# First operands loaded in parts, weights split by one engine, and two pieces of TensorE's head in another order

**Profiler page.** The page is one execution under the profiler, slowest core; times in us unless marked ns, Lnnn a source line. Parts: engine busy times, 40 slices in busy tenths (PEclk is TensorE's granted clock), DMA queues, the critical chain, the costliest instruction groups (busy, mean ns, idle before and its releaser), DMA issues.

```text
span 2060.2 us, 103914 instructions
## 1 busy us (share of the span) xinstructions
PE 2007.0 (97%) x44544; PEld 1730.3 (84%) x44544; DVE 1563.2 (76%) x1997; ACT 1363.1 (66%) x1855; POOL 1450.7 (70%) x745
## 2 busy tenths in 40 slices
PE   6899999999999999999999999999999999999994
PEld 5788888888888888888888888888888888888883
DVE  4667877877877877777777778778778778778776
ACT  4556666666676676676676666666666666666765
POOL 4566677777677777777777777777767777776764
PEclk9999999999999999999999999999999999999997
DMA  4233333343332442343343333333333334333423
GB/s 116 66 97 87 84 97 97 105 117 92 109 117 86 111 121 84 109 123 86 107 117 94 107 113 98 107 108 93 117 98 103 117 93 108 117 87 112 119 72 129
DMA packets 246424, 212.21 MB, mean 103 GB/s; under 512 B 48768, under 2 KB 180352, under 8 KB 246400
## 3 DMA queue, kind: packets, MB, share of 16 engines
q1 hardware_dynamic: 246400, 211.88, 35.5%
HBM read 111.16 MB, written 33.55 MB: 70 GB/s over the span
## 4 chain that ended last, share of the span: by engine, by line
PE 96%; DVE 1%; issue 1%; POOL 1%; ACT 0%; DMA 0%; ACTq 0%; SPq 0%; POOLq 0%; DVEq 0%
PE proj L286 36%; PE scores L286 35%; PE scores L350 10%; PE att L391 9%; PE att L369 4%; PE proj L369 3%; DMA res<-w_in_t_dram 0%; DVE soft L631 0%; POOL soft L823 0%; POOL res L840 0%; POOL soft L817 0%; DVE top L639 0%; DVE stats L669 0%; DVE o_lo L618 0%; DVE total L643 0%
## 5 line engine op out<-in xcount | busy, mean ns | idle before, releaser
L817 POOL TENSOR_TENSOR soft<-soft,top 128x1024 f32<-128x1024 f32 x256 | 495.2, 1934 | 400.3 <-DVE top L639 400.3
L823 POOL TENSOR_TENSOR soft<-soft,inv_total 128x1024 f32<-128x1024 f32 x256 | 488.3, 1907 | 134.8 <-DVE inv_total L647 134.6
L631 DVE TENSOR_TENSOR soft<-scores,key_neg 128x1024 f32<-128x1024 f32 x256 | 312.2, 1219 | 160.8 <-PE scores L350 155.2
L643 DVE TENSOR_REDUCE total<-soft 128x16 f32<-128x1024 f32 x256 | 312.3, 1220 | 57.0 <-ACT soft L488 43.3
L286 PE MATMUL proj<-ctx_hi,w_in_lo 128*128 128x512 f32 x1024 | 336.7, 410 | 10.7 <-DVE w_in_lo L729 10.7
L484 ACT ACTIVATE softT<-att 128x1024 f32<-128x1024 f32 x128 | 131.2, 1025 | 300.5 <-PE att L369 300.5
L286 PE MATMUL proj<-ctx_lo,w_in_hi 128*128 128x512 f32 x1024 | 322.4, 396 | 1.2 <-issue 1.2
L286 PE MATMUL proj<-ctx_hi,w_in_hi 128*128 128x512 f32 x1024 | 323.1, 397 | 0.0
L639 DVE TENSOR_REDUCE top<-soft 128x16 f32<-128x1024 f32 x256 | 312.4, 1220 | 8.8
L499 ACT ACTIVATE o_hi<-att,bias_in 128x512 fp32r<-128x512 f32 x254 | 161.0, 685 | 207.7 <-PE att L391 207.7
L488 ACT ACTIVATE soft<-soft 128x1024 f32<-128x1024 f32 x256 | 269.9, 1054 | 21.5 <-POOL soft L817 20.9
(11 more groups left out here) (56 smaller groups left out, 3443.6 us busy)
## 6 DMA issues: line engine op xcount, KB each, us to landing
v<-v_new SPq DMA_DIRECT2D x512, 128.0 KB, 2.4
ctx_raw<-ctx_dram SPq DMA_DIRECT2D x64, 512.0 KB, 5.7
mask<-mask_dram SPq DMA_DIRECT2D x128, 256.0 KB, 3.4
x_raw<-x_dram SPq DMA_DIRECT2D x64, 512.0 KB, 4.4
out_dram<-res SPq DMA_DIRECT2D x64, 512.0 KB, 2.7
key_mask<-mask_dram SPq DMA_DIRECT2D x128, 64.0 KB, 3.0
res<-w_in_t_dram SPq DMA_DIRECT2D x2, 768.0 KB, 6.2
res<-w_out_t_dram SPq DMA_DIRECT2D x2, 256.0 KB, 5.3
```

Of the source, the lines that this page charges most:

```text
L631: nc.vector.tensor_tensor(soft[l][:, hf].rearrange("p r c g k -> p r (c g k)"), scores[:, :, hf * cols:(hf + 1) * cols], key_neg[:, hf].re ...
L643: nc.vector.reduce_sum(total[:, l, hf, :], per_softmax(soft[l][:, hf]), AX.X).then_inc(totalled, 1)
L817: nc.gpsimd.tensor_tensor(per_softmax(soft[l][:, hf]), per_softmax(soft[l][:, hf]), top[:, l, hf, :].unsqueeze(2).to_broadcast([P, SOFTMAX ...
L823: nc.gpsimd.tensor_tensor(per_softmax(soft[l][:, hf]), per_softmax(soft[l][:, hf]), inv_total[:, l, hf, :].unsqueeze(2).to_broadcast([P, S ...
```

**Starting point.**

| what | value |
|---|---|
| time, median of 3 runs | 2062.45 us (2062.18 to 2065.03) |
| profiled execution, its own time | 2062.28 us |
| span in the profile | 2060.2 us |
| TensorE (PE) busy | 2007.0 us, 97% |
| VectorE (DVE) busy | 1563.2 us, 76% |
| ScalarE (ACT) busy | 1363.1 us, 66% |
| GpSimd (POOL) busy | 1450.7 us, 70% |
| mean granted TensorE clock | 0.99 |

**Task.**

```python
def layer(x, ctx, masks, W_in, b_in, W_out, b_out):
    q, k, v = (ctx.T @ W.T + b for W, b in split3(W_in, b_in))   # 256 x 256 each
    scores = q @ k.T / sqrt(32) + where(mask > 0, 0, -1e9)       # in each chunk of 64, each head
    out = softmax(scores) @ v
    out = (out @ W_out.T + b_out).T * masks + x
    return (out - mean) * rsqrt(var + 1e-5)                      # over the 2048 tokens
```

**Patch.** The first context block is loaded in two halves and layer 0's input weights in three parts (keys, queries, values). VectorE makes both hi and lo of all weights; ScalarE makes hi of the two context halves, GpSimd their lo. TensorE first multiplies zeros (six products), then makes the first key tile in the order in which its operands are ready. The scores of unit 1 stand ahead of the transposes of unit 0, and block 0's units are written out instead of `pe_block(0)`. In ScalarE's first unit the copy of the next context (hi) comes after the last value store.

```diff
--- before.py
+++ after.py
@@ -135,13 +135,19 @@
                      for l in range(LAYERS)]
 
 
-        w_loaded, bias_loaded = [sem(f"w_loaded{k}") for k in range(4)], sem("bias_loaded")
+
+        first_ctx_loaded = [sem(f"first_ctx_loaded{k}") for k in range(KT)]
+        first_w_loaded = [sem(f"first_w_loaded{what}") for what in range(3)]
+        w_loaded, bias_loaded = [None] + [sem(f"w_loaded{k}") for k in range(1, 4)], sem("bias_loaded")
         ctx_loaded, x_loaded, keymask_loaded = sem("ctx_loaded"), sem("x_loaded"), sem("keymask_loaded")
         mask_loaded = [sem("mask0_loaded"), sem("mask1_loaded")]
         v_moved, out_stored = sem("v_moved"), sem("out_stored")
 
         ident_ready, consts_ready = sem("ident_ready"), sem("consts_ready")
+        first_w_hi_ready, first_w_lo_ready = sem("first_w_hi_ready"), sem("first_w_lo_ready")
+        first_ctx_hi_ready, first_ctx_lo_ready = sem("first_ctx_hi_ready"), sem("first_ctx_lo_ready")
         w_hi_ready, w_lo_ready, bias_q_ready = sem("w_hi_ready"), sem("w_lo_ready"), sem("bias_q_ready")
+        warm_ready = sem("warm_ready")
 
         q_filled, k_filled, v_filled, w_filled = sem("q_filled"), sem("k_filled"), sem("v_filled"), sem("w_filled")
         scores_filled, probsT_filled, att_filled = sem("scores_filled"), sem("probsT_filled"), sem("att_filled")
@@ -242,8 +248,19 @@
                     sp.wait_ge(ctx_lo_ready, r + 3)
                     load_ctx(r + 3)
 
-            load_ctx(0)
-            sp.dma_start(w_in_raw[0], w_in_t[0].rearrange("(k p) n -> p k n", p=P)).then_inc(w_loaded[0], 16)
+            def load_first_ctx(k):
+                sp.dma_start(ctx_raw[:, k], at(ctx_blocks, 0)[:, k]).then_inc(first_ctx_loaded[k], 16)
+
+            def load_first_w(what):
+                cols = slice(what * CH, (what + 1) * CH)
+                sp.dma_start(w_in_raw[0][:, :, cols], w_in_t[0].rearrange("(k p) n -> p k n", p=P)[:, :, cols])\
+                  .then_inc(first_w_loaded[what], 16)
+
+            load_first_w(1)
+            load_first_ctx(0)
+            load_first_ctx(1)
+            load_first_w(0)
+            load_first_w(2)
             for l in range(LAYERS):
                 sp.dma_start(bias_in[:, l], b_in[l]).then_inc(bias_loaded, 16)
                 sp.dma_start(bias_out[:, l], b_out[l]).then_inc(bias_loaded, 16)
@@ -293,6 +310,32 @@
                        [(w[:, k, cols], c[:, k, :]) for w, c in
                         ((w_in_lo[l], ctx_hi), (w_in_hi[l], ctx_lo), (w_in_hi[l], ctx_hi)) for k in range(KT)],
                        filled)
+
+
+            def project_first():
+                cols = slice(KT * P, (KT + 1) * P)
+                hi, lo, dst = w_in_hi[0], w_in_lo[0], proj[:, 0, :]
+                pe.wait_ge(first_w_hi_ready, 1)
+                pe.wait_ge(first_ctx_hi_ready, 1)
+                nc.tensor.matmul(dst, hi[:, 0, cols], ctx_hi[:, 0, :], start=True, stop=False)
+                pe.wait_ge(first_w_lo_ready, 1)
+                nc.tensor.matmul(dst, lo[:, 0, cols], ctx_hi[:, 0, :], start=False, stop=False)
+                pe.wait_ge(ctx_hi_ready, 1)
+                nc.tensor.matmul(dst, hi[:, 1, cols], ctx_hi[:, 1, :], start=False, stop=False)
+                nc.tensor.matmul(dst, lo[:, 1, cols], ctx_hi[:, 1, :], start=False, stop=False)
+                pe.wait_ge(first_ctx_lo_ready, 1)
+                nc.tensor.matmul(dst, hi[:, 0, cols], ctx_lo[:, 0, :], start=False, stop=False)
+                pe.wait_ge(ctx_lo_ready, 1)
+                nc.tensor.matmul(dst, hi[:, 1, cols], ctx_lo[:, 1, :], start=False, stop=True).then_inc(k_filled, 1)
+
+
+            def warm_up():
+                pe.wait_ge(warm_ready, 1)
+                for _ in range(6):
+                    nc.tensor.matmul(proj[:, 1, 0:2 * P], masked_out[:, 0, 0:P], masked_out[:, 0, 0:2 * P],
+                                     start=True, stop=True)
+
+
 
             def project_values(l, half):
                 for j in range(2):
@@ -417,17 +460,34 @@
                 for l in range(LAYERS):
                     pe_unit(i, l)
 
-            pe.wait_ge(w_lo_ready, 1)
-            pe.wait_ge(ctx_lo_ready, 1)
+            warm_up()
+            project_first()
+            pe.wait_ge(first_w_lo_ready, 2)
+            project(0, 0, 0, 1, q_filled)
+            for bank in range(2):
+                fill_qk(0, 0, 1, bank)
+            pe.wait_ge(first_w_lo_ready, 3)
+            for half in range(HALVES):
+                fill_v(0, 0, half)
+            pe.wait_ge(w_lo_ready, 3)
+            pe.wait_ge(ident_ready, 2)
+
+
+            score(0)
             for m in range(KT):
                 for bank in range(2):
-                    fill_qk(0, 0, m, bank)
+                    fill_qk(1, 1, m, bank)
             for half in range(HALVES):
-                fill_v(0, 0, half)
-
-            pe.wait_ge(w_lo_ready, 4)
-            pe.wait_ge(ident_ready, 2)
-            pe_block(0)
+                fill_v(1, 1, half)
+            score(1)
+            for hf in range(HALVES):
+                transposes(0, 0, hf)
+            pe.wait_ge(ctx_lo_ready, 2)
+            for m in range(KT):
+                for bank in range(2):
+                    fill_qk(2, 0, m, bank)
+            for half in range(HALVES):
+                fill_v(2, 0, half)
             with pe.Fori(1, BLOCKS - 1) as i:
                 pe_block(i)
 
@@ -450,7 +510,7 @@
         @block.scalar
         def _(act):
             def split_ctx_hi(i):
-                act.wait_ge(ctx_loaded, 16 * (i + 1))
+                act.wait_ge(ctx_loaded, 16 * i)
 
                 reached(act, v_filled, 4 * i)
                 nc.scalar.activation(ctx_hi[:], ctx_raw[:], ACT.Copy).then_inc(ctx_hi_ready, 1)
@@ -531,22 +591,23 @@
                 exponentials(u, l, 1)
                 store_q(u + 1, 1 - l, 1)
                 store_v(u + 1, 0)
+
+                first = isinstance(i, int) and i == 0
+                if first:
+                    store_v(u + 1, 1)
                 if l == 0 and exists(i + 1, BLOCKS):
                     split_ctx_hi(i + 1)
-                store_v(u + 1, 1)
+                if not first:
+                    store_v(u + 1, 1)
 
             def act_block(i, n=None, norm0=False, norm1=False):
                 for l in range(LAYERS):
                     act_unit(i, l, n, norm0, norm1)
 
-            split_ctx_hi(0)
-            for l in range(LAYERS):
-                act.wait_ge(w_loaded[l], 16)
-                nc.scalar.activation(w_in_hi[l][:], w_in_raw[l], ACT.Copy).then_inc(w_hi_ready, 1)
-            for l in range(LAYERS):
-                act.wait_ge(w_loaded[2 + l], 16)
-                nc.scalar.activation(w_out_hi[l][:], w_out_raw[l], ACT.Copy).then_inc(w_hi_ready, 1)
-
+            for k in range(KT):
+                act.wait_ge(first_ctx_loaded[k], 16)
+                nc.scalar.activation(ctx_hi[:, k], ctx_raw[:, k], ACT.Copy)\
+                  .then_inc((first_ctx_hi_ready, ctx_hi_ready)[k], 1)
             act.wait_ge(bias_loaded, 64)
             act.wait_ge(bias_q_ready, 1)
             for m in range(KT):
@@ -722,15 +783,27 @@
                 if exists(i + 1, BLOCKS):
                     dve.wait_ge(key_neg_ready, i + 2)
 
+            nc.vector.memset(masked_out[:, 0, 0:2 * P], 0.0).then_inc(warm_ready, 1)
             dve.sem_inc(w_taken, TAKEN)
-            for k, (lo, hi, raw) in enumerate([(w_in_lo[l], w_in_hi[l], w_in_raw[l]) for l in range(LAYERS)] +
-                                              [(w_out_lo[l], w_out_hi[l], w_out_raw[l]) for l in range(LAYERS)]):
-                dve.wait_ge(w_hi_ready, k + 1)
-                nc.vector.tensor_tensor(lo[:], raw, hi[:].bitcast(f32), ALU.subtract).then_inc(w_lo_ready, 1)
-                if k == 0:
+            for n, what in enumerate((1, 0, 2)):
+                cols = slice(what * CH, (what + 1) * CH)
+                dve.wait_ge(first_w_loaded[what], 16)
+                nc.vector.tensor_copy(w_in_hi[0][:, :, cols], w_in_raw[0][:, :, cols]).then_inc(first_w_hi_ready, 1)
+
+                dve.wait_ge(first_w_hi_ready, n + 1)
+                nc.vector.tensor_tensor(w_in_lo[0][:, :, cols], w_in_raw[0][:, :, cols],
+                                        w_in_hi[0][:, :, cols].bitcast(f32), ALU.subtract).then_inc(first_w_lo_ready, 1)
+                if n == 0:
                     dve.wait_ge(bias_loaded, 64)
                     nc.vector.tensor_scalar(bias_q[:], bias_in[:, :, 0:KT], SCALE, None, ALU.mult)\
                       .then_inc(bias_q_ready, 1)
+            for n, (lo, hi, raw) in enumerate([(w_in_lo[1], w_in_hi[1], w_in_raw[1])] +
+                                              [(w_out_lo[l], w_out_hi[l], w_out_raw[l]) for l in range(LAYERS)]):
+                dve.wait_ge(w_loaded[n + 1], 16)
+                nc.vector.tensor_copy(hi[:], raw).then_inc(w_hi_ready, 1)
+
+                dve.wait_ge(w_hi_ready, n + 1)
```

(6 more changed lines are left out.)

**After the run.** The kernel needs nearly the same time, 0.30% less.

The changed kernel takes 2056.14 us (median of 7 runs, 2053.81 to 2056.69) against 2062.45 us: 6.3 us less, a ratio of 0.997 with a 95% interval of 0.9962 to 0.9979. A second series on one chip gave 2055.92 against 2060.86 us, 4.9 us less (0.9970 to 0.9988). The profiled execution took 2056.69 us, with a span of 2054.9 us (before: 2060.2).

A forecast was written before the change was run, and what follows sets the result against it. The prediction took TensorE to bound the body, so head savings last: 5.8 us at the front plus 2.1 us from unit 1's earlier scores make 7.9 us, giving 2054.5 us, range 2051 to 2059.

The forecast's parts named there:

- TensorE bounds the body, so time saved in the head lasts: Body: TensorE is busy 32.00 of 32 us at full clock, so time saved in the head should reach the end whole.
- is issue, and stays: First attend: the gap of 1.66 us was put down to instruction issue and expected to remain.
- Front, 5.8 us: Kernel start to first scores: with weights in parts and split early, scores start near 17 us instead of 22.86; 5.8 us.
- the fast pace: First products: zeros bring about 0.62 us a pair instead of 1.05 before query products at about 9.4 us.
- The new order, 2.1 us: Unit 1's scores ahead of unit 0's transposes: they start 2.6 us earlier, of which 2.1 us remain at the next scores.
- The slower rival: Head: late loads and about 6 us of extra copies push first scores past 23 us; about 2067 us, slower chance 0.04.

**Why the prediction's range held, and where its steps missed.**

The main cause of the measured outcome is the head: operands in parts and the scores of unit 1 ahead of unit 0's transposes. In two profiles of the changed kernel the scores of unit 2 start 3.5 and 4.6 us earlier than before. Without the zeros, and so with TensorE's code in its old place, the kernel still took 4.0 and 5.2 us less than before in two series. The whole change took 6.3 and 4.9 us less. How the gain divides between the two pieces is less sure: the order alone took 2.45 us off, and operands in parts without the order were not run. In the same series the two together, without the zeros, took 1.5 us less than the order alone.

The prediction said 7.9 us less, 2054.5 us with a range of 2051 to 2059; measured were 2056.14 us. That it lies so near is partly luck: in its first profile the changed kernel's head had won 3.5 us, which alone would give about 2059 us, the edge of the range, and a second series gave 1.4 us less gain than the first.

**TensorE bounds the body, so time saved in the head lasts: held, with a leak.** The body stayed full (32.00 of 32 us). But between head and full body lies the first pass of TensorE's loop, which the prediction counted only as a gap that "is issue, and stays". It did not stay: in one profile of the changed kernel, with gaps 1.3 us longer in sum and a clock granted at 0.82 instead of 1.00 from 56 to 66 us, 0.8 of 3.5 us were left three units later; in another 4.25 of 4.6 us. This is a spread between executions that the step had no term for.

**Front, 5.8 us: mis-sized; 1.6 and 2.7 us were measured at the first scores.** Three terms of the path to the first scores, forecast for 17 us and found at 21.23, account for the 4.2 us. The biases landed at 9.85 us, not 8, and query products began at 11.15 instead of 9.4: 1.75 us. About 8 us is where they landed before the change (3.52 us plus 4.5 to 4.8); their last load is now issued 1.29 us later (4.81 against 3.52), behind three more transfers, and the forecast had no term for that. The zeros were to bring the fast pace. But most of them ran at the slow one themselves (634 ns a record until 4.8 us, the last three 379), and the fast pace lasted for only two real products: it fell at 8.4 us, after waits of 1.08 and 0.67 us for the context halves (clock 0.55 from 8 to 12 us). So 18 products took 6.15 us instead of about 4.2: 1.95 us. Without any zeros the same 18 took 5.86 us. The rest, 0.5 us, is the storing of the values and the wait behind it. The Trainium skill, page "TensorE: Matmul & The Clock Gate" (section "Part 1: The HAM clock gate"), says that the moment at which the pace changes differs from run to run of the same kernel. The traces agree: a second profile of the changed kernel had 0.79 where the first had 0.55, and in it all twelve records of zeros ran at the slow pace.

**The zeros: not a cause.** With them cut to 8 columns the kernel took 1.3 us more than the whole change on the same chip; with them left out, 1.4 us less than with the 8-column ones, in each of two series. Runs of one kernel differ by about 3 us or more, so none of these differences is far clear of noise; taken as they are, the zeros' work and their added instructions about cancel. The prediction made the fast pace a condition of its estimate, and the condition failed.

**The new order, 2.1 us: right.** From the first scores to unit 2's scores the profile won 1.9 us beyond the front, and the order alone brought unit 2's scores 2.0 us forward. Alone it took 2.45 us off the time, with an interval of 0.9983 to 1.0002, so the timed figure is barely clear of zero. As forecast, unit 1's scores then wait only for the stored values.

**What the sum did not contain.** The six zero products put 24 instructions in front of TensorE's program. All seven traces with them have lost a gap of 2.0 to 2.3 us in the tail, and have longer gaps in the loop's first pass (the first two are 3.6 to 4.2 us in sum, without them 2.1 to 2.9). Put alone into the kernel before, they took 0.8 and 1.5 us off, with both intervals holding 1 and reaching to 3.1 us less at most. In a single trace of the changed kernel this shift made body and tail look like the source of 4.5 of 5.3 us; the timed runs of the place alone refute that. The traces with those instructions show a body shorter by 1 to 2.8 us, and the times show little of it. In part the traces themselves take it back: in three of the seven the stretch behind the body, from unit 126 to 127, is 1.7 us longer. In part they are not typical: the kernel before with only those instructions added was profiled once in the fastest of its ten executions. The rest is open.

**The slower rival**, late loads and VectorE's splits pushing the first scores past 23 us, did not come: VectorE ended its last split at 17.2 us, ahead of the values (20.3). The copies that it took over measured 3.1 us in sum, where this rival counted about 6.

**What to carry to other kernels.**

Time won in a head must be followed through the first pass of the loop behind it, where gaps, here beside instruction fetches, and the clock can swallow it in one execution and not in the next. Before a gain is put down to a mechanism, undo the parts one at a time and time them: a trace is one execution, and instructions added in front also move the code behind them. When a load is cut in parts, count what every further issue does to the loads behind it: here the last bias load, 1 KB, was issued 1.29 us later, and VectorE stood 5.18 us before the query weights. Issuing the biases first is the obvious next thing to try; no run here tried it.

**What the runs showed of the hardware beyond that.**

Executions of one kernel differ by some us, in part with the mean granted clock of the run: of the first seven of the changed kernel the one at 0.991 took 2053.81 us, and the four at 0.989 took 2056.14 to 2056.69. The clock is not all of it: the kernel before with 8-column zeros in front took 2059.07 and 2064.24 us, both at 0.989.

TensorE's gaps beside fetches of instructions are not small where scores and attends follow each other, with a product every 12 ns or so (128 in 1.59 us): 1.3 to 3.2 us apiece in the first pass of the changed kernel's loop. A shift of 24 instructions moved one from the attend into the scores, put twelve more products behind the one at unit 126 (79 instead of 67), and removed one of 2.31 us elsewhere.

The clock's record can hide the slow pace at the start: before the change the first products ran at 1.05 us a pair until about 16 us while the windows of 8 to 16 us gave a granted clock of 1.00. The same pair took 1.05 us at a recorded 0.59 in the changed kernel. Its zeros, too, took 634 ns each and later 379 while the record read 1.00 throughout.
